# One load issued later, and three reorderings around the attention's maxima

**Trace summary.** How to read it: one execution, slowest core, us unless ns; L and a number is a source line. 1 busy time by engine, 2 the same in 40 slices (tenths; PEclk the granted TensorE clock), 3 DMA queues, 4 the chain that set the end, 5 groups by cost and what they waited for, 6 DMA issues and landing times.

```text
span 96.3 us, 3503 instructions; the slowest of 8 cores (95.0 to 96.3 us)
## 1 busy us (share of the span) xinstructions
PE 85.7 (89%) x1564; PEld 72.3 (75%) x1564; DVE 59.6 (62%) x209; ACT 27.6 (29%) x51; POOL 6.9 (7%) x20
## 2 busy tenths in 40 slices
PE   6996999969499995979999989599999998999980
PEld 2325889858399784968997879499999986888860
DVE  4363065837407734683609999996999999953001
ACT  6200210530844325323369452424221300000000
POOL 7160210110000000200000000200000000000000
DMA  2989452143331221213333311332340000001001
GB/s 43 222 214 310 167 134 69 56 116 109 108 97 45 90 78 43 78 44 103 109 116 106 76 43 52 73 104 97 116 109 10 0 0 0 7 7 54 0 0 54
DMA packets 5950, 7.84 MB, mean 81 GB/s; under 512 B 432, under 2 KB 4912, under 8 KB 5936
## 3 DMA queue, kind: packets, MB, share of 16 engines
q1 hardware_dynamic: 5936, 7.63, 27.7%
HBM read 7.36 MB, written 0.26 MB: 79 GB/s over the span
## 4 chain that ended last, share of the span: by engine, by line
PE 40%; DVE 25%; issue 23%; DMA 7%; ACT 1%; POOLq 1%; POOL 1%; SPq 0%
PE b_ps L711 22%; PE b_ps L960 10%; DMA first_sb<-first 7%; DVE m_neg L495 3%; DVE top_i L557 2%; PE b_ps L897 2%; DVE top_s L548 2%; DVE hs L644 1%; DVE m_neg L494 1%; DVE hs L639 1%; PE b_ps L911 1%; DVE probs L626 1%; PE b_ps L882 1%; DVE probs L282 1%; PE b_ps L867 1%
## 5 line engine op out<-in xcount | busy, mean ns | idle before, releaser
L929 PE MATMUL b_ps<-xn_t,down_sb 128*128 128x128 f32 x128 | 16.4, 279 | 0.0
L929 PEld LDWEIGHTS b_ps<-xn_t,down_sb 128*128 128x128 f32 x128 | 15.1, 192 | 0.6 <-issue 0.4
L960 PE MATMUL b_ps<-up_sb,hs 128*128 128x256 f32 x64 | 14.6, 383 | 0.0
L960 PEld LDWEIGHTS b_ps<-up_sb,hs 128*128 128x128 f32 x64 | 11.8, 190 | 1.8 <-issue 0.3
L372 ACT ACTIVATE probs<-b_ps 128x1024 f32<-128x1024 f32 x8 | 7.8, 1023 | 8.6 <-PE b_ps L711 8.6
L405 ACT ACTIVATE hs<-b_ps 128x512 f32<-128x512 f32 x8 | 4.8, 598 | 11.5 <-PE b_ps L929 11.5
L773 PE MATMUL b_ps<-const-bfloat16-1.0 128*128 128x512 bf16 x16 | 6.4, 585 | 0.8 <-PEq L1127 0.8
L711 PEld LDWEIGHTS b_ps<-k_rep,q_own 32*128 32x128 f32 x192 | 6.1, 187 | 0.5
L493 DVE TENSOR_REDUCE m_neg<-b_ps 128x4 f32<-128x256 f32 x4 | 1.7, 426 | 7.5 <-PE b_ps L711 7.5
L495 DVE TENSOR_REDUCE m_neg<-b_ps 128x8 f32<-128x1280 f32 x4 | 5.9, 1480 | 0.0
L711 PE MATMUL b_ps<-k_rep,q_own 32*128 32x128 f32 (+2 forms) x192 | 5.7, 263 | 0.0
(11 more groups left out here) (109 smaller groups left out, 141.1 us busy)
## 6 DMA issues: line engine op xcount, KB each, us to landing
down_sb<-down_t SPq DMA_DIRECT2D x8, 256.0 KB, 3.2
up_sb<-up SPq DMA_DIRECT2D x8, 256.0 KB, 2.7
first_sb<-first SPq DMA_DIRECT2D x1, 710.0 KB, 6.9
cb<-c_bf SPq DMA_DIRECT2D x1, 640.0 KB, 9.2
fwq_sb<-fwq SPq DMA_DIRECT2D x2, 256.0 KB, 2.9
second_sb<-second SPq DMA_DIRECT2D x1, 385.0 KB, 7.9
x_all<-x SPq DMA_DIRECT2D x1, 256.0 KB, 3.2
wo_sb<-wo SPq DMA_DIRECT2D x1, 256.0 KB, 9.3
```

Of the source, the lines that this page charges most:

```text
L929: last = nc.tensor.matmul(h_ps[c][:, i * T:(i + 1) * T], down_sb[:, k, a * NK:(a + 1) * NK], xn2_t[b][:, k, :], start=(k == 0), stop=(k == ...
L960: last = nc.tensor.matmul(up_ps[b][:, 0:HID], hs[b][:, a, :], up_sb[:, a, :], start=(a == 0), stop=(a == NI1 - 1))
```

**Timings so far.**

| what | value |
|---|---|
| time, median of 3 runs | 99.7 us (98.72 to 101.34) |
| the profiled execution's own time | 98.17 us |
| its span, slowest core (all cores) | 96.3 us (95.0 to 96.3) |
| PE busy | 85.7 us, 89% |
| DVE busy | 59.6 us, 62% |
| ACT busy | 27.6 us, 29% |
| x load, issue to landing | 256 KB, 3.2 us |
| first load | 710 KB, 6.9 us |
| second load | 385 KB, 7.9 us |
| constants `cb` | 640 KB, 9.2 us |
| granted TensorE clock | 1.00 on the slowest core |

**Task.**

```python
x = x + tanh(g_xattn) * attention(layernorm(x), ctx) @ Wo   # 32 heads of 8, 8 key heads
x = x + tanh(g_ffn) * product_key_ffn(layernorm(x))

# attention: q from [ctx, x]; keys and values from ctx (window 64) and from x (window 32)
scores = q @ k.T / sqrt(8) + alibi;  softmax over both sources;  @ v
# product_key_ffn: query, two sets of 4 x 128 sub-keys, top 8 of each, top 8 of the 64 sums
hidden = silu(x @ e_down[picked]) * relu(final_scores);  out = hidden @ e_up[picked]
```

**Patch.** SyncE waits for x to have landed before it issues the second load and those behind it. VectorE spreads the last group's queries before it copies the turned maxima of group 0, and takes the indices of the first batch's top keys before it normalises group 2. ScalarE does the first half of group 3's exponentials ahead of the copy of group 2's output. TensorE does `scores(2)` in two parts with the transposition of the first batch's output between them, and `max_scores(3)` in two parts with the transposition of the second layer norm's rows between them; `turn_max(3)` comes behind `sub_keys(0)`. Within `scores`, the far keys' matmuls now come between the near blocks, for all groups.

```diff
             load(first_sb[:, :], first[:, :], first_loaded)
+
+            sp.wait_ge(x_loaded, 16)
             load(second_sb[:, :], second[:, :], second_loaded)
...
             sims_copy(0)
+            exps(3, (0,))
             o_copy(2)
-            exps(3)
+            exps(3, (1,))
...
             maxima(0)
+            spread_q(3)
             max_copy(0)
-            spread_q(3)
             maxima(1)
...
             best = top_halves(0)
+            pairs = top_pairs(0, best)
             att_normalise(2)
-            pairs = top_pairs(0, best)
             ranks_of = top_best(*pairs)
...
-            def max_scores(s):
+            def max_scores(s, pieces=range(len(PIECES))):
                 b, c = divmod(s, NC)
+                rows = [slice(32 * g, 32 * g + 32) for g in range(NG4)]
+                if 0 in pieces:
+                    max_constants(s)
+                for n, at, width, to in [PIECES[i] for i in pieces]:
+                    for g, r in enumerate(rows):
+                        last = mm(score_ps[s][:, g, to:to + width], q_own[r, b, c, n].rearrange("p j q -> p (j q)"), k_rep[r, b, c, at:at + width],
+                                  start=False, stop=True)
+                if len(PIECES) - 1 in pieces:
+                    last.then_inc(max_filled, 1)
...
-            def scores(s):
+            def scores(s, parts=range(2)):
...
+                if 0 in parts:
+                    if s == 0:
+                        pe.wait_ge(k_pad_set, 1)
+                    if c == 0:
+                        pe.wait_ge(k_far_set, 2 * b + 3)
+                    pe.wait_ge(max_ready, s + 1)
+                    near(0)
+                    near(2)
+                    for i, n in enumerate(FAR):
+                        for g, r in enumerate(rows):
+                            mm(score_ps[s][:, g, 0:128], k_far[r, b, c, i, :], q_own[r, b, c, n].rearrange("p j q -> p (j q)"), start=False, stop=False)
+                if 1 in parts:
+                    near(3)
+                    near(1)
...
             outputs(1)
-            scores(2)
+            scores(2, (0,))
             transpose_o(0)
+            scores(2, (1,))
             project_o(0)
             project_v(1)
-            max_scores(3)
+            max_scores(3, range(3))
             transpose_xn2(0)
+            max_scores(3, range(3, 6))
             query(0)
+            sub_keys(0)
             turn_max(3)
-            sub_keys(0)
             scores(3)
```

More of the change, by code:

```diff
@@ L781, in transpose_xn, with max_constants @@
                 last.then_inc(xn_transposed, 1)
-            def max_scores(s):
+            def max_scores(s, pieces=range(len(PIECES))):
+                b, c = divmod(s, NC)
+                rows = [slice(32 * g, 32 * g + 32) for g in range(NG4)]
[7 more added lines that the diff above has]
+                    last.then_inc(max_filled, 1)
+            def max_constants(s):
                 b, c = divmod(s, NC)
@@ L801, in max_scores @@
                     mm(score_ps[s][:, g, :], cb[r, B_SLOPE + 128 * c:B_SLOPE + 128 * c + 128], cb[r, B_KPOS1:B_KPOS1 + 512], start=False, stop=False)
[L802 to L806, removed]
             def turn_max(s):
@@ L810, in turn_max, with near @@
                 nc.tensor.transpose(score_ps[s][:, 0, 0:64].bitcast(BF16), m_cols[s][:, :], cb[:, B_IDENT:B_IDENT + 128]).then_inc(max_turned, 1)
-            def scores(s):
+            def scores(s, parts=range(2)):
                 b, c = divmod(s, NC)
[L814 to L818, removed]
                 rows = [slice(32 * g, 32 * g + 32) for g in range(NG4)]
-                for n in (0, 2, 3, 1):
+                def near(n):
                     for g, r in enumerate(rows):
@@ L823, in scores @@
                            start=(n == 0), stop=False)
-                for i, n in enumerate(FAR):
-                    for g, r in enumerate(rows):
[L826 to L831, removed]
@@ L832, in scores @@
-                for n in range(NBLK):
-                    for g, r in enumerate(rows):
-                        last = mm(score_ps[s][:, g, 128 * n:128 * n + 128], cb[r, B_MAX2 + 128 * n:B_MAX2 + 128 * n + 128], m_rows[s][r, :],
-                                  start=False, stop=True)
-                last.then_inc(scores_filled, 1)
+                if 0 in parts:
[9 more added lines that the diff above has]
+                            mm(score_ps[s][:, g, 0:128], k_far[r, b, c, i, :], q_own[r, b, c, n].rearrange("p j q -> p (j q)"), start=False, stop=False)
@@ new lines, in scores @@
+                if 1 in parts:
+                    near(3)
+                    near(1)
+                    for g, r in enumerate(rows):
+                        mm(score_ps[s][:, g, 0:128], cb[r, B_MASK2:B_MASK2 + 128], cb[r, B_EYE:B_EYE + 128], start=False, stop=False)
+                    for g, r in enumerate(rows):
+                        mm(score_ps[s][:, g, 128:512], cb[r, B_MASK2 + 128:B_MASK2 + 256],
+                           cb[r, B_EYE:B_EYE + 128].unsqueeze(1).broadcast_to([32, 3, 128]), start=False, stop=False)
+                    for n in range(NBLK):
+                        for g, r in enumerate(rows):
+                            last = mm(score_ps[s][:, g, 128 * n:128 * n + 128], cb[r, B_MAX2 + 128 * n:B_MAX2 + 128 * n + 128], m_rows[s][r, :],
+                                      start=False, stop=True)
+                    last.then_inc(scores_filled, 1)
```

**Outcome.** The median of all runs fell from 99.31 us to 97.81 us (20 runs each), by 1.5 us. The 97.81 us lie within the range of the prediction and 0.4 us above its likeliest case.

The account below looks back on a forecast made before the run. Until the last DVE stretch TensorE, 89% busy, was taken to bound the kernel. Terms of 1.0 + 0.35 + 0.75 + 0.45 made 2.55 us, of which 2.3 were taken: 97.4 us, between 95.9 and 98.9.

Parts of the forecast that it names:

- likeliest case: The whole kernel's time, forecast at 97.4 us after taking 2.3 us off.
- largest term: The first load: holding later loads until x is in was to take 1.0 us off the slowest core.
- The start: First projection on the slowest core, begun at 8.09 us: holding later loads until x is in was to gain 1.0 us.
- The last queries' spread ahead of the copy: Release of the second maxima pass: the spread ends about 0.5 us earlier, key copies limit the gain to 0.35 us.
- Group 2's output transposed halfway: Ahead of the output projection: transposing halfway hides a 1.06 us wait and moves the layer norm forward as far.
- The last maxima pass and the last scores: Group 3's last scores: DVE's 2.85 us of maxima hold them, so about 0.75 of 1.6 us arrives.
- The reordering on ScalarE and VectorE: At the last scores: 0.3 us from the exponentials' half ahead of the copy, 0.15 us from reordered DVE work.
- What reaches the end: After the last scores: later waits on DVE keep their distance from TensorE, so most of 2.55 us arrives, 2.3 taken.
- The rival: Second load takes 7.9 us again, landing near 11.9; start's gain lost, 98.8 us; chance of within 2% was 0.42.

**Why the prediction was right in direction and wrong in its largest term.**

**Main cause of the outcome.** The kernel gained about 1.3 us (ratio 0.9872; 99.31 to 97.81 us at the median of all runs) because TensorE, which sets the pace, waits less in the attention part; nothing was gained at the start. Against the beginning of the first projection, the second batch's query projection came 1.08 us earlier: 0.36 us through the last queries' spread (that change alone: 54.48 to 54.12 us), 0.44 us through TensorE's new order (that order alone: 54.48 to 54.04), and by difference 0.28 us through the halves of the exponentials and VectorE's order. The distances carry these shares; the ratios of the two parts run alone, 0.9965 (0.9928 to 1.0002) and 0.9982 (0.9957 to 1.0006), don't tell them from nothing. With the whole change but without the wait for x the ratio was 0.9875 (0.9832 to 0.9918), the same.

**The start: wrong.** The prediction took 1.0 us off the slowest core, because holding the second load until x is in would clear the queues for the first load. With that wait alone the kernel took 98.43 us against 98.37, ratio 1.0015 (0.9986 to 1.0045), and the latest core began its first projection at 8.67 us. The step that failed is that a second load issued only when x is in leaves the queues to the first load. It doesn't: packets of the second load began to move 2.8 to 4.0 us after the queue's first packet before, and 3.0 to 4.6 after, though the issue came 1.8 to 2.6 us later. Before, the second load's turn came at 4.6 to 5.8 us of the span; in the kernel after, x was in at 3.4 to 4.2, so the wait for it holds little back. And 26 to 77 of the second load's 128 packets still started before the first load's last one had ended (57 to 93 before). Holding everything until the first load itself had landed brought the latest core from 8.14 to 7.46 us in one execution, and then the second load was late: 99.02 us against 98.4. So the clearing that the prediction had in mind may be worth up to 0.7 us, but the wait for x doesn't bring it about.

That one core begins at 6.7 us and another at 8.1 was read as what the core's own queue did. Even with nothing behind the first load the cores lay between 6.65 and 7.46 us. What spreads them wasn't settled. On core 5 of the kernel after the DMA rate falls to 17 GB/s for a whole microsecond, with the first load's end still to come (columns: window, its length, busy time of PE, PEld, DVE, ACT and POOL, clock, DMA share, GB/s):

```profile
4.00:5.00 1.00, 1.00 (x4) 0.31 (x3) 0.93 (x4) 0.00 (x0) 0.13 (x1) 1.00 2.00 187
5.00:6.00 1.00, 1.00 (x4) 0.44 (x3) 0.80 (x4) 0.00 (x0) 0.89 (x2) 1.00 0.09 17
6.00:7.00 1.00, 1.00 (x5) 0.25 (x2) 0.58 (x1) 0.00 (x0) 0.56 (x2) 1.00 0.99 296
```

Its DMA engines weren't idle in that microsecond: a packet is counted where it starts, the row before has a share of 2.00, and packets that started there took up to 2.3 us. All eight cores load at that time; that they slow each other is a conjecture.

**The last queries' spread ahead of the copy: right.** Predicted 0.35 us, limited by the key copies; measured 0.36 to 0.37, with the key copies as releaser, and 0.36 us were left at the second batch's query projection.

**Group 2's output transposed halfway: right, a little too large.** It was to hide the 1.06 us wait ahead of the output projection. With TensorE's order alone the projection came 0.79 us earlier, since the second part of the scores was finished only then; the wait of 1.06 us is gone.

**The last maxima pass and the last scores: right in kind, too large in size.** Predicted were 0.75 us at the last scores; with TensorE's order alone it was 0.44 (37.21 to 36.77 us). The prediction named VectorE's 2.85 us of maxima as what holds them. In the traces it is rather their place: the transposes stand in the middle of the pass, so VectorE's maxima start behind them (32.84 us after the first projection, 33.06 before, though TensorE's output projection had come 1.15 us earlier), and the turn stands behind the sub-keys, so VectorE's copy between turn and scores, which the sub-keys covered before, lies open (0.54 us from the turn's start at 43.89 to the scores at 44.43, 0.32 of it a wait). VectorE had the split maxima ready at 43.70, before the turn. With the pass whole again and the turn ahead of the sub-keys, the rest of the change left as it is, the last scores came 1.13 us earlier than before instead of 0.80, the second batch's query projection 1.42 instead of 1.08, and the maxima started at 31.93. The ratio was 0.9837 (0.9795 to 0.9878), which overlaps that of the whole change (0.9845 to 0.9900), so it is the distances that show this. The two were put back together, so the shares of the pass and of the turn aren't known. The split took away a wait of 0.55 us that was cheaper to keep: its gain at the query projection was 0.07 us (32.71 against 32.78).

**The reordering on ScalarE and VectorE: right in kind, too large.** Predicted 0.3 and 0.15 us, by difference 0.28 together. From the last scores to the second batch's query projection, TensorE needed 17.27 us before and with its order alone, and 16.99 in the kernel after: 0.28 us. Neither was run alone.

**What reaches the end: right.** It said that later waits on VectorE keep their distance from TensorE. Ahead of the second batch's coefficients TensorE waited for VectorE up to 0.37 us before, and up to as much after. At these coefficients the gain was still 0.96 us (73.06 to 72.10), and 1.06 without the wait for x, one execution each.

**The rival: not seen.** The prediction's way to no gain was that the second load takes 7.9 us again and holds the first query projection. That projection began 3.9 to 4.0 us after TensorE's first one on all cores before and after: the second load, issued at 3.4 to 4.2 us, took 4.9 to 6.5 us and was in time.

The sum was 2.55 us, of which 2.3 were taken, and faster by over 2% was held likelier than not (0.55); it came out at 1.3%. Without the 1.0 us of the start the sum is 1.55, against 1.08 in the distances and 1.3 by the ratio. The measured time lies in the range because that was wide enough for an empty term. That it came within 0.4 us of the likeliest case is in part luck: the 97.4 us were counted down from 99.7, and the kernel before measured 99.31 over its 20 runs.

**What to carry to other kernels.**

Before a load is held back to favour one ahead of it in the same queue, look at when its first packets move: if they already wait their turn, a later issue changes little. In this kernel only a hold until the first one's landing removed them, and the second load then landed 3.1 to 5.5 us after its issue, too late on some cores. When work is moved into another engine's wait, follow what the moved work itself released: here a wait of 0.55 us on the bound engine was cheaper than starting VectorE's maxima later and laying its copy open. And take effects of 0.3 us in a kernel whose start varies by 1.5 us from distances within the trace, counted from the last common event, rather than from the total.

**What the runs showed that I had not expected.**

- The first load of 710 KB landed anywhere from 6.3 to 8.6 us over the cores of the eight kernels traced (the first projection began at 6.32 to 8.67). A single execution's slowest core says little about the start: a load that is late on core 0 is late on core 5 or 1 next time.
- TensorE's records show pauses that no wait for another engine explains, named "issue": on core 0 of the kernel after 0.56 us in the first batch's second coefficients at 70 to 71 us, on core 7 1.43 us, right before its clock fell. From one matmul's start to the next, the pauses over 0.3 us in these coefficients are 0.34 to 1.61 us long. They stand on 16 of the 64 cores traced (five in the kernel after, one before), always ahead of the same matmul, the 52nd of those coefficients. In each case a 16 KB packet of queue q8, which the page names "instruction", had ended 1.3 to 1.6 us before that matmul; ahead of the longest pause the packet took 2.49 us, where it took 0.9 to 1.5 on the 48 other cores. It looks as if TensorE waited for its own instructions; no run tests this. By the second batch's coefficients core 0 had taken part of its pause back, since on cores without one TensorE waits up to 0.37 us for VectorE there.
